# Splitting an expert's weights three blocks ahead, half of it in front of the gate, with closing parts in every group

**Trace summary.** One profiled execution on the slowest core, in us unless ns is written; L12 is line 12 of the kernel. 1 busy time (PEld: TensorE's weight loads), 2 busy tenths in 40 slices (PEclk: granted clock), 3 DMA queues, 4 the chain that ended last, 5 costly groups with the idle time before them and its releaser, 6 DMA issues.

```text
span 293.6 us, 6041 instructions
## 1 busy us (share of the span) xinstructions
PE 275.6 (94%) x1422; PEld 221.5 (75%) x1423; DVE 158.9 (54%) x322; ACT 145.0 (49%) x298; POOL 110.0 (37%) x94
## 2 busy tenths in 40 slices
PE   6999999999999999999999999899999999999950
PEld 2977887777677788888888888678888788787730
DVE  0893653988996777536435534853647433232310
ACT  2716624323486777537446636844847343433320
POOL 0000000002217254753745554465464555554430
PEclk9999999999999999999999999999999999999996
DMA  7995111005998999999995896596566666657252
GB/s 231 410 368 214 71 38 72 37 2 71 259 384 260 281 295 230 275 289 284 232 287 114 162 279 115 110 301 123 89 130 91 129 109 117 105 109 113 38 71 36
DMA packets 17494, 50.88 MB, mean 173 GB/s; under 512 B 3536, under 2 KB 3536, under 8 KB 17424
## 3 DMA queue, kind: packets, MB, share of 16 engines
q0 software_dynamic: 9744, 22.61, 41.4%
q1 hardware_dynamic: 7136, 25.81, 24.1%
q10 hardware_dynamic: 576, 2.10, 1.9%
HBM read 35.75 MB, written 16.85 MB: 179 GB/s over the span
## 4 chain that ended last, share of the span: by engine, by line
PE 75%; DVE 10%; ACT 4%; issue 3%; DMA 3%; DVEq 1%; POOLq 1%; SPq 0%; ACTq 0%
PE bank L929 22%; PE bank L931 21%; PE bank L930 21%; PE bank L1017 5%; DMA wcond<-cond_w 3%; PE bank L994 3%; DVE w_lo L642 2%; PE bank L955 1%; DVE z_lo L793 1%; ACT w_hi L431 1%; POOLq L93 1%; DVE acond L789 0%; DVE wc_lo L604 0%; ACT L454 0%; ACT o_sb L468 0%
## 5 line engine op out<-in xcount | busy, mean ns | idle before, releaser
L1202 POOL DMA_INDIRECT out_rows<-o_sb,row_i x34 | 55.0, 1618 | 37.6 <-issue 24.6
L929 PE MATMUL bank<-w_hi,x_hi 128*128 (+1 forms) x152 | 63.2, 416 | 0.3 <-issue 0.3
L931 PE MATMUL bank<-w_hi,x_lo 128*128 (+1 forms) x152 | 59.5, 391 | 0.0
L930 PE MATMUL bank<-w_lo,x_hi 128*128 (+1 forms) x152 | 59.4, 391 | 0.0
L1185 POOL DMA_INDIRECT xg<-y_rows,row_i x39 | 40.7, 1044 | 45.1 <-DVE acond L808 36.4
L642 DVE TENSOR_TENSOR w_lo<-raw,w_hi (+1 forms) x72 | 45.5, 685 | 9.7 <-ACT w_hi L431 9.1
L454 ACT ACTIVATE bcond<-bank 128x256 f32<-128x256 f32 x46 | 17.7, 384 | 53.0 <-PE bank L931 53.0
L468 ACT COPY o_sb<-bank 128x512 f32<-128x512 f32 x46 | 26.8, 583 | 33.6 <-PE bank L931 33.6
L793 DVE TENSOR_TENSOR z_lo<-bank,z_hi 128x256 fp32r<-128x256 f32 x46 | 19.3, 421 | 40.5 <-ACT z_hi L458 38.9
L431 ACT CAST w_hi<-raw (+1 forms) x72 | 39.6, 619 | 2.9 <-issue 2.5
L929 PE MATMUL bank<-w_hi,z_hi 128*128 (+1 forms) x92 | 37.3, 405 | 3.8 <-DVE z_lo L793 3.8
(11 more groups left out here) (158 smaller groups left out, 378.6 us busy)
## 6 DMA issues: line engine op xcount, KB each, us to landing
raw<-weights SPq DMA_DIRECT2D x24, 768.0 KB, 7.2
y_rows<-y_sb SPq DMA_DIRECT2D x8, 256.0 KB, 2.0
out_rows<-o_sb POOLq DMA_DIRECT2D x8, 256.0 KB, 7.5
xT<-x_t ACTq DMA_DIRECT2D x3, 512.0 KB, 8.0
xg<-y_rows,row_i POOLq DMA_INDIRECT x39, 4.2
out_rows<-o_sb,row_i POOLq DMA_INDIRECT x34, 5.0
xT<-x_t SPq DMA_DIRECT2D x1, 512.0 KB, 7.4
wcond<-cond_w SPq DMA_DIRECT2D x1, 512.0 KB, 9.5
```

What stands on the lines that cost most here:

```text
L929: mm(acc, hi(c), wh(c), start=(c == 0), stop=False)
L930: mm(acc, hi(c), wl(c), start=False, stop=False)
L931: last = mm(acc, lo(c), wh(c), start=False, stop=(c == of - 1))
L1202: pool.indirect_dma_start(out=out, out_offset=bass.IndirectOffsetOnAxis(ap=row_i[:, b:b + 1], axis=0), in_=o_sb[:, b % OUTS], in_offset=No ...
```

**Timings so far.**

- median of 3 runs: 295.54 us (294.94 to 296.44)
- the profiled execution: 295.37 us, span 293.6 us
- TensorE (PE) busy: 275.6 us, 94% of the span
- VectorE (DVE), ScalarE (ACT), GpSimd (POOL) busy: 158.9, 145.0, 110.0 us
- TensorE's granted clock: 0.991
- weight casts and subtractions: 72 each, 12 entries of six pieces
- PE busy from 88 to 100 us: 11.37 of 12 us
- PE busy from 100 to 132 us, and 253 to 266 us: 32.00 of 32 us, 13.00 of 13 us
- PE busy from 266 to 270 us, 270 to 275 us, 275 to 283 us: 3.69 of 4, 4.63 of 5, 7.40 of 8 us
- PE busy from 283 us to the end: 0.62 us

**Task.**

```python
# cond: x (8,128,512) -> y; 8 LoRA experts of rank 16, top 2 by logits + 5 * one_hot(language)
base = jnp.einsum('btd,od->bto', x, W)
h = jnp.einsum('btd,erd->bter', x, A)
y = base + 2.0 * jnp.einsum('bter,bte,eor->bto', h, gates, B)
# ffn: 16 experts, top 4 by sigmoid score + bias, normalised weights cw; hidden 512, inner 256
g = jnp.einsum('th,eih->eti', y, Wg)
u = jnp.einsum('th,eih->eti', y, Wu)
zw = jax.nn.silu(g) * u * cw.T[:, :, None]
out = jnp.einsum('eti,ehi->th', zw, Wd)
out = out + jax.nn.silu(y @ Sg.T) * (y @ Su.T) @ Sd.T      # the shared expert
result = x + out
```

**Patch.** The table's column SPLIT, which named at block b the entry three after the one that began at block b-1, now names the entry that begins three blocks later (or two, where its place was not free before). In a step, the first three pieces of the entry named a block ago come in front of the gate (ScalarE) and of z's product (VectorE), the other three behind; before, the first three came behind the product of one step and the other three behind that of the next. Loads of raw weights are issued one ahead of the wait for the last. Each group carries its own closing part, reached when it is the last and jumped over otherwise; GpSimd's last stores use fixed columns in place of copied ones. VectorE's weighting of tokens, half of the block numbers and three register loads come earlier or in another order.

```diff
             def later(n, place, turn):
-                with sp.If(n < entries):
-                    sp.wait_ge(w_split, n - (RAWS - 1))
-                    sp.sem_inc(sp_tick, 1)
-                    load(n, place)
-                    announce(place, turn)
+                with sp.If(n < entries + 1):
+                    with sp.If(n < entries):
+                        sp.wait_ge(w_split, n - (RAWS - 1))
+                        sp.sem_inc(sp_tick, 1)
+                        load(n, place)
+                    announce((place - 1) % RAWS, turn - (place == 0))
...
@@ ScalarE, step
                 high_z(b + (TILES - 1), 1 - par)
                 high_x(b + 1, 1 - par)
+                if b > 2:
+                    pieces(begun, 0, b - 1)
                 entries = beginning, act.value_load(split_at(b + 1), min_val=0, max_val=E)
...
                     else:
                         pieces(begun, 1, b)
-                    pieces(beginning, 0, b)
                 evacuate(b + (TILES - 1), 1 - par, (u - 1) % OUTS, turn)
...
+            def close(g):
+                if g < GROUPS:
+                    with act.If(half > 0):
+                        block_steps(g * UNROLL + HEAD, g + SHARED_TURNS, HALF_GROUP)
+                        finish(g * UNROLL + (HEAD + HALF_GROUP - 1), HALF_GROUP - 1, g + (SHARED_TURNS + 1))
+                with act.If(half < 1):
+                    finish(g * UNROLL + (HEAD - 1), UNROLL - 1, g + SHARED_TURNS)
+
             def groups_from(g):
+                if g > 0:
+                    with act.If(groups < g + 1):
+                        close(g)
                 if g < GROUPS:
                     with act.If(groups > g):
                         block_steps(g * UNROLL + HEAD, g + SHARED_TURNS, UNROLL)
                         groups_from(g + 1)
 
             groups_from(0)
-            with act.If(half < 1):
-                finish(groups * UNROLL + (HEAD - 1), UNROLL - 1, groups + SHARED_TURNS)
-            with act.If(half > 0):
-                block_steps(groups.with_bounds(max_val=GROUPS - 1) * UNROLL + HEAD, groups + SHARED_TURNS, HALF_GROUP)
-                finish(groups * UNROLL + (HEAD + HALF_GROUP - 1), HALF_GROUP - 1, groups + (SHARED_TURNS + 1))
...
@@ VectorE, count_entries and tabulate
-                stt(junk[:, 1], blocks_begin[:], const("lane_before"), live_nth[:], ALU.is_equal, ALU.mult, accum_out=first_of[:])
+                for k, later in enumerate(("lane", "lane_2", "lane_3")):
+                    stt(junk[:, 5 + k], blocks_begin[:], const(later), live_nth[:], ALU.is_equal, ALU.mult, accum_out=begins[:, k:k + 1])
...
-                link(ts(after[:, 0:1], first_of[:], float(AHEAD), None, ALU.add))
+                now, in_2, in_3 = (begins[:, k:k + 1] for k in range(3))
+                link(stt(due[:, 0:1], now, 2.0, in_2, ALU.add, ALU.is_equal))
                 nc.vector.tensor_copy(place_i[:], tab[:, ENTRY:ENTRY + 1])
-                link(stt(after[:, 1:2], after[:, 0:1], last_entry, after[:, 0:1], ALU.is_le, ALU.mult))
+                stt(due[:, 1:2], tab[:, ENTRY:ENTRY + 1], 2.5, in_3, ALU.add, ALU.is_gt)
+                link(tt(due[:, 2:3], due[:, 0:1], in_2, ALU.mult))
                 ts(place_i[:], place_i[:], PLACES - 1, None, ALU.bitwise_and)
-                link(stt(tab[:, SPLIT:SPLIT + 1], first_of[:], 0.5, after[:, 1:2], ALU.is_gt, ALU.mult))
+                link(stt(due[:, 3:4], in_3, due[:, 1:2], due[:, 2:3], ALU.mult, ALU.max))
+                link(stt(tab[:, SPLIT:SPLIT + 1], due[:, 3:4], AHEAD + 1.5, due[:, 3:4], ALU.is_gt, ALU.mult))
...
@@ VectorE, routing between the shared tiles
-                       4: [lambda: blocks_of_slots(0), lambda: blocks_of_slots(1)],
+                       4: [weigh, lambda: blocks_of_slots(0)],
...
-                             2: [count_entries, tabulate], 3: [assign_slots, part_slots, weigh],
-                             4: [lambda: lanes(0, 0, CHOICES // 4)],
+                             2: [count_entries, tabulate], 3: [assign_slots, part_slots],
+                             4: [lambda: blocks_of_slots(1), lambda: lanes(0, 0, CHOICES // 4)],
...
                 if t == TILES - 1:
+                    of_step = None, None, dve.value_load(expert_at(0), min_val=0, max_val=E - 1)
+                    groups = dve.value_load(group_count[0:1, 0:1], min_val=1, max_val=GROUPS)
+                    half = dve.value_load(half_count[0:1, 0:1], min_val=0, max_val=1)
                     low_x(0, 0)
...
-                    fixed(1, HALF, THIRD)
                 if t == TILES - 2:
-                    fixed(1, THIRD, PIECES)
+                    fixed(1, HALF, PIECES)
...
@@ VectorE, step (groups_from and close as on ScalarE)
                 low_z(b + (TILES - 1), 1 - par)
                 low_x(b + 1, 1 - par)
+                if b > 2:
+                    pieces(begun, 0)
                 following = (beginning, dve.value_load(split_at(b + 1), min_val=0, max_val=E),
                              dve.value_load(expert_at(b + 1), min_val=0, max_val=E - 1))
...
                     else:
                         pieces(begun, 1)
-                    pieces(beginning, 0)
                 return following
...
@@ GpSimd
-            def column_of_last(b, buf):
-                nc.gpsimd.tensor_copy(add_col[buf][:], row_i[:, bass.ds(b, 1)]).then_inc(add_col_ready, 1)
...
+            def close(g):
+                end = HEAD + g * UNROLL
+                for b in range(end - 2, end):
+                    add_rows(b)
+                if g < GROUPS:
+                    with pool.If(half > 0):
+                        for b in range(end, end + HALF_GROUP):
+                            add_rows(b)
+
             def groups_from(g):
+                if g > 0:
+                    with pool.If(groups < g + 1):
+                        close(g)
```

More of the change, by code:

```diff
@@ L59 @@
                   ("choice", TOPK * E), ("iota_c", CE),
-                  ("lane", 1), ("lane_before", 1)):
+                  ("lane", 1), ("lane_2", 1), ("lane_3", 1)):
     CONST_COLS[_name] = (_at, _at + _n)
@@ L86, in constants @@
     put("lane", lane[:, None])
-    put("lane_before", lane[:, None] - 1)
+    put("lane_2", lane[:, None] + 2)
+    put("lane_3", lane[:, None] + 3)
     return c
@@ L186, in build @@
         live_nth = sb("live_nth", [P, E])
-        junk = sb("junk", [P, 5, E])
-        first_of = sb("first_of", [P, 1])
-        after = sb("after", [P, 2])
+        junk = sb("junk", [P, 8, E])
+        begins = sb("begins", [P, 3])
+        due = sb("due", [P, 4])
         ENTRY, OFFSET, EXPERT, SPLIT, ROW, BEGIN = range(6)
@@ L202, in build @@
         row_i = sb("row_i", [P, COLS], I32)
-        add_col = [sb(f"add_col{i}", [P, 1], I32) for i in range(4)]
         pipe = nc.sbuf_base + (-nc.sbuf_base) % 32
@@ L294, in build @@
         rows_landed = [sem(f"rows_landed{i}") for i in range(OUTS)]
-        add_col_ready = sem("add_col_ready")
         pool_tick = sem("pool_tick")
@@ L366, in _ @@
             load(RAWS + 1, 1)
-            for n in range(RAWS, TOPK + 1):
-                announce(n % RAWS, n // RAWS)
+            announce(0, 1)
             def later(n, place, turn):
-                with sp.If(n < entries):
-                    sp.wait_ge(w_split, n - (RAWS - 1))
-                    sp.sem_inc(sp_tick, 1)
-                    load(n, place)
-                    announce(place, turn)
-            FIRST, LAST = -(-(TOPK + 1) // RAWS), ENTRIES // RAWS
+                with sp.If(n < entries + 1):
[4 more added lines that the diff above has]
+                    announce((place - 1) % RAWS, turn - (place == 0))
+            FIRST, LAST = -(-(TOPK + 1) // RAWS), (ENTRIES + 1) // RAWS
             for n in range(TOPK + 1, FIRST * RAWS):
@@ L382, in _ @@
                     later(turn * RAWS + place, place, turn)
-            for n in range(LAST * RAWS, ENTRIES):
+            for n in range(LAST * RAWS, ENTRIES + 1):
                 later(n, n % RAWS, n // RAWS)
@@ L822, in _, with split_at, expert_at @@
             after_z = {1: [order_choices], 3: [count_groups, rows_of_tables],
-                       4: [lambda: blocks_of_slots(0), lambda: blocks_of_slots(1)],
+                       4: [weigh, lambda: blocks_of_slots(0)],
                        5: [lambda: lanes(0, CHOICES // 4, CHOICES // 2), lambda: lanes(1, 0, CHOICES // 4)]}
             after_product = {0: [lambda: rank_experts(TILES // 2 - 1), choose], 1: [assign_blocks],
-                             2: [count_entries, tabulate], 3: [assign_slots, part_slots, weigh],
-                             4: [lambda: lanes(0, 0, CHOICES // 4)],
+                             2: [count_entries, tabulate], 3: [assign_slots, part_slots],
+                             4: [lambda: blocks_of_slots(1), lambda: lanes(0, 0, CHOICES // 4)],
                              5: [lambda: lanes(1, CHOICES // 4, CHOICES // 2)]}
+            def split_at(b):
```

(20 more changed lines are left out.)

**Effect.** Slower: a run takes 3.6% more time than it did.

The changed kernel takes 305.92 us (305.3 to 308.44, 4 runs) against 295.39 us (294.94 to 296.44): a ratio of 1.0363, 95% interval 1.0325 to 1.0401. It is 3.6% slower, some 10.5 us. The direction was forecast; the time lies above the range.

The account below looks back on a forecast made before the run. The prediction took TensorE to bound the kernel: 6.3 us lost at seven splits less 2.2 us won gave +4.1 us. It forecast 299.6 us, 8 in 10 between 293 and 304, with 0.60 for slower.

Parts of the forecast that it names:

- 2.2 us won: Expected gain from TensorE's idle time: splits spread over steps, closing parts following directly, and register loads moved ahead.
- TensorE sets the end: In the expert blocks TensorE almost never waits (busy 7.02 of 8 us from 184 us); only changes to its idle time count.
- The product comes 1.9 us late: In a split step, casts, subtractions and register loads move z's start from 268.72 to 270.6; 0.8 us lateness is free.
- The discount: Per split step, 0.9 us was taken instead of 1.1 us over the slack, because the register loads may overlap.
- Seven splits pay: Of twelve weight sets split, five are at fixed places, so seven delay z's product: 6.3 us in all.
- the last shared step: Last step of the shared expert: 0.63 us of TensorE idle time to be won, part of it VectorE's two register loads.
- The pile-up of two experts: Two experts' splits falling in one step cost TensorE 0.98 us; spreading the splits was to win it.
- the closing jump: Jump to the closing part; ScalarE's and VectorE's late starts near it cost up to 0.31 + 0.37 + 0.60 us, counted as winnable.
- The jumps over the closing parts: Skips over each group's closing part when it is not the last: an unknown little cost, given no number.
- The other side that the prediction named: Pieces fit ScalarE's and VectorE's waits, TensorE never waits for z, only gains remain: 293 us; chance of faster 0.27.

**Why the prediction had the direction and the main cause, but not the size.**

The main cause of the 3.6% is that three weight pieces stand in front of VectorE's product z in a step. Two register loads stood in front of the product before too, but in time that VectorE spent waiting for the gate; behind the pieces they add to the row. With these pieces put back behind the product (and the casts behind the gate on ScalarE), and all else as in the changed kernel, it took 299.42 us instead of 305.92 (1.0110 of the kernel before instead of 1.0363): 6.5 us by the times, 7.5 us by the ratios. Two smaller causes were not in the prediction at all: raw weights loaded earlier, and buffers moved by 64 bytes. The step that failed is the sum, 6.3 us lost and 2.2 us won: it had no term for either, and both cost time.

- **TensorE sets the end, and only its waits count.** This held for waits, but was not all: TensorE also became slower while busy. A step without any wait takes 4.85 us instead of 4.75, at the same granted clock (1.00 in both).
- **The product comes 1.9 us late, 1.1 us over the slack, taken as 0.9 us.** The lateness was right. The product started 4.44 us after the cast of x in the changed kernel and 2.59 us before, 1.85 us later; the transposes that need it waited 0.82 us at the first split, and up to 1.1 us at others. The discount, that the register loads might overlap, was wrong: they stand 0.76 us between the last subtraction and the product, and moved in front of the subtractions they hold those up instead (305.52 us, TensorE's wait for the product 6.2 us in all instead of 5.4).
- **Seven splits pay, 6.3 us.** The count was right (seven waits in the trace). The size was a little low: 6.5 to 7.5 us by the run with the pieces put back.
- **2.2 us won.** Right in part, and the size too high. On the last shared step VectorE was to do its register loads earlier: the step after it fell from 5.67 to 4.84 us, but TensorE has new waits of 0.30, 0.35 and 0.75 us shortly before, for VectorE's routing and for the first gathered rows, and from the shared expert's first matmul to the end of that step it took 48.50 us, and 48.77 before. The pile-up of two experts did not go: the step took 6.30 us before and takes 6.01 now, as its split waits like the others. With the pieces put back behind the product it sat four blocks earlier (6.28 us, before 4.76). At the closing jump one of two long steps got shorter (5.43 to 4.86 us), the other did not (5.34 and 5.30), and the rest to the end of the span fell from 17.3 to 17.0 us. The shorter steps alone make 1.7 us; with the new waits taken off and the end added it is some 1.5 us for 2.2.
- **Loads issued ahead had no term.** This failed. The kernel before with only this part changed took 298.87 us for 295.79 (1.0108, 1.0079 to 1.0136), 3.1 us more. The earlier loads raise the traffic from 100 to 120 us from about 270 to about 330 GB/s; GpSimd's adds of rows wait for landings that come later (7.65 us at once, before 1.97), the gathers stand behind the adds in its order, and TensorE waits for rows, 2.68 us at 132 us. The diff showed the earlier loads and the page showed the transfer engines busy nine tenths of that time or more; the question what the earlier loads collide with was not asked. In the changed kernel itself TensorE's waits for rows come to 2.2 us, 0.75 us of it at the first block, where the loads alone caused none; putting the loads back there was not run. The Trainium skill's page "SBUF — State Buffer", in the table of "A bandwidth-pool intuition that's wrong", puts HBM to one core at about 358 GB/s. The changed kernel moved 369 GB/s from 110 to 120 us and 412 GB/s from 87 to 90 us, so the figure is no ceiling here, and the measurement decides: the runs show later landings and the order of GpSimd's queue, not a lack of bandwidth.
- **Moved buffers had no term.** This failed too. The larger scratch tiles move the buffers of the split x and z by 64 bytes, off a multiple of 128. The kernel before with just this shift took 298.28 us for 296.22 (1.0064, 1.0043 to 1.0085); the changed kernel with the shift undone 303.46 us (1.0235 of the kernel before instead of 1.0363), with steps of 4.75 us again.
- **The jumps over the closing parts cost an unknown little.** No wait of TensorE in the trace ends with them. The Trainium skill's page "Runtime: NRT & Kernel Launch", section "Instruction fetch mechanics", says that a taken branch out of the fetched window makes the engine wait for its code. The trace has more code fetched (43 packets on the instruction queue, before 31). GpSimd's gaps at 110 and 124 us come in the kernel before too once the loads are issued ahead, without any such jumps. What the jumps cost by themselves was not run.
- **Added up by the ratios:** 7.5 us for the place of the pieces, 1.9 us for the shift and 3.2 us for the loads, less 1.5 us won, are 11.1 us, against 10.5 to 10.7 measured. With the shift as it came out in the changed kernel (3.8 us) they are 13.0 us. The terms were taken one at a time and need not add up, so the sum does not show that nothing else is in it.
- **The other side that the prediction named,** that the pieces fit into the engines' waits, did not happen: VectorE waited 1.28 us for the gate, and three subtractions take 1.90 us.

**What to carry to other kernels.**

An engine's wait in front of an operation is free room only up to the slack of whoever needs its result, and register loads and the lag behind the engine that feeds it count as work in that row; put filler work behind the operation that the bottleneck waits for. Issue a load earlier only after looking at what lands in that time and who queues behind it. When the bottleneck's time per instruction changes with its program unchanged, compare the addresses of its operands: an added scratch tile can move them.

**What the runs showed of the hardware that was not expected.**

Matmuls of 128x512 (float32 operands, split) whose stationary operands (split x and z) lie 64 bytes past a multiple of 128 run at 0.700 us for three instead of 0.681 us, 2.8% slower, at the same granted clock (1.00); a step of 18 such matmuls and six transposes takes 4.85 us instead of 4.75. Shifting the buffers in the kernel before and shifting them back in the kernel after both showed it. Which of the moved buffers does it was not tried, and no other distance than 64 bytes; products with x and with z were slower alike, and the shared expert's products with y, whose operands did not move, were not (about 0.692 us in both).

VectorE's register loads were not hidden under the vector instruction in front of them: two loads put 0.76 us between the last subtraction and the product, or, moved ahead, make the gap in front of the subtractions 1.64 us instead of 0.48.
